# Gated graph layer: chunk 7 split into high and low parts as well, on seven half buffers, with three of the nodes' high parts in the last block's place of other tiles

**Trace summary.** How to read it: one execution, slowest core, us unless ns; L and a number is a source line. 1 busy time by engine, 2 the same in 40 slices (tenths; PEclk the granted TensorE clock), 3 DMA queues, 4 the chain that set the end, 5 groups by cost and what they waited for, 6 DMA issues and landing times.

```text
span 1864.9 us, 28483 instructions
## 1 busy us (share of the span) xinstructions
PE 1802.2 (97%) x9192; PEld 1456.1 (78%) x9192; DVE 1684.7 (90%) x2719; ACT 1367.5 (73%) x1681; POOL 0.8 (0%) x7
## 2 busy tenths in 40 slices
PE   8999999999689999999999999999999999999997
PEld 3666655666489999999788888888888888888875
DVE  2788868888899999995999999999999999999997
ACT  2767658777698888886777777777777777777774
POOL 0000000000000000000000000000000000000000
PEclk9999999999889999999999999999999999999999
DMA  9977767788535555555999999999999999999992
GB/s 385 370 273 254 279 238 280 281 307 325 193 128 190 187 191 186 186 193 184 339 345 348 346 355 347 348 346 353 347 348 347 353 346 348 347 347 346 357 352 104
DMA packets 76957, 545.48 MB, mean 293 GB/s; under 512 B 8672, under 2 KB 8672, under 8 KB 11232
## 3 DMA queue, kind: packets, MB, share of 16 engines
q1 hardware_dynamic: 76896, 544.64, 79.8%
HBM read 542.51 MB, written 2.10 MB: 292 GB/s over the span
## 4 chain that ended last, share of the span: by engine, by line
PE 76%; DVE 14%; issue 6%; DMA 2%; ACT 2%; DVEq 0%; SPq 0%; ACTq 0%
PE acc L435 66%; PE epi L435 9%; DVE ring L1084 7%; DVE ring L1460 2%; DMA ring<-in_adj 2%; DVE work L1087 1%; PE epi L665 1%; DVE t L1090 1%; ACT adj_hi L981 0%; DVE lifted L1087 0%; DVE stats L1104 0%; DVE adj_lo L1084 0%; DVE sc L1084 0%; DMA ring<-in_adj_rows 0%; DVE mv L1107 0%
## 5 line engine op out<-in xcount | busy, mean ns | idle before, releaser
L1084 DVE TENSOR_TENSOR adj_lo<-ring,adj_hi 128x1024 fp32r<-128x1024 f32 x794 | 921.8, 1220 | 66.5 <-ACT adj_hi L981 60.8
L981 ACT ACTIVATE adj_hi<-ring 128x1024 fp32r<-128x1024 f32 x794 | 779.1, 1048 | 68.8 <-PE acc L435 38.0
L435 PE MATMUL acc<-adj_hi,value_hi 128*128 128x512 f32 x1280 | 508.4, 397 | 4.4 <-DVE adj_lo L1084 4.4
L435 PE MATMUL acc<-adj_hi,value_lo 128*128 128x512 f32 x1280 | 499.5, 390 | 0.0
L435 PE MATMUL acc<-adj_lo,value_hi 128*128 128x512 f32 x1280 | 499.3, 390 | 0.0
L435 PEld LDWEIGHTS acc<-adj_hi,value_hi 128*128 128x128 f32 x1280 | 240.9, 188 | 58.3 <-issue 7.3
L435 PEld LDWEIGHTS acc<-adj_lo,value_hi 128*128 128x128 f32 x1280 | 240.8, 188 | 52.5 <-issue 3.4
L435 PEld LDWEIGHTS acc<-adj_hi,value_lo 128*128 128x128 f32 x1280 | 240.5, 188 | 50.8
L910 ACT ACTIVATE ring<-ring,minus_max 128x2048 f32<-128x2048 f32 x64 | 128.4, 2006 | 30.5 <-DVE minus_max L1460 29.5
L1084 DVE TENSOR_TENSOR ring<-ring,xT 128x1536 f32<-128x1536 f32 (+2 forms) x65 | 146.5, 2254 | 2.9 <-ACT work L920 2.0
L435 PE MATMUL acc<-x_gru,pair 128*128 128x128 f32 x1024 | 125.8, 278 | 13.4 <-ACT pair L939 13.3
(11 more groups left out here) (213 smaller groups left out, 2042.5 us busy)
## 6 DMA issues: line engine op xcount, KB each, us to landing
ring<-in_adj SPq DMA_DIRECT2D x448, 1024.0 KB, 4.8
ring<-in_adj_rows SPq DMA_DIRECT2D x64, 1024.0 KB, 5.2
x_in<-in_x_nodes SPq DMA_DIRECT2D x8, 256.0 KB, 14.2
out<-x_gru SPq DMA_DIRECT2D x8, 256.0 KB, 5.4
xT<-in_x_feats SPq DMA_DIRECT2D x1, 1792.0 KB, 23.4
w<-in_weights SPq DMA_DIRECT2D x1, 704.0 KB, 10.8
w<-in_weights SPq DMA_DIRECT2D x1, 384.0 KB, 23.9
brow<-in_rows SPq DMA_DIRECT2D x1, 320.0 KB, 13.0
```

Source lines behind the costliest of these rows:

```text
L435: return nc.tensor.matmul(o, lhsT, rhs, start=start, stop=stop)
L981: nc.scalar.activation(adj_hi[hi_buffer(p, c, h)][:, :, :], ring[:, c, part, :], ACT.Copy).then_inc(hi_ready, 1)
L1084: return v.tensor_tensor(o, a, b, op)
```

**Timings so far.**

| what | us |
|---|---|
| median of 3 runs (lowest to highest) | 1869.38 (1867.65 to 1871.86) |
| the profiled execution: its time | 1866.66 |
| the profiled execution: its span | 1864.9 |
| busy over the span: PE, DVE, ACT | 1802.2, 1684.7, 1367.5 |
| window 137.60 to 169.20, one block of the gated layer: PE, DVE, ACT busy | 31.60, 27.21, 22.11 |
| window 45.00 to 74.40, block 1: PE, DVE, ACT busy | 29.40, 22.91, 20.54 |

**Task.**

```python
def _L0_gnn_ref(states, adj, ...):
    agg = adj @ states                      # 4096 x 4096 times 4096 x 128, fp32
    msg = relu(agg @ W_msg.T + b_msg)
    return _gru_cell(msg, states, W_ih, W_hh, b_ih, b_hh)
x = _layernorm(x + _L0_gnn_ref(x, adj, ...))
x = _layernorm(x + _L1_gnn_ref(x, adj, ...))   # hyperbolic layer
x = _layernorm(x + _L2_gnn_ref(x, adj, ...))   # attention
x = _layernorm(x + _L3_gnn_ref(x, ..., adj, adj, ...))   # five aggregations with MLPs
```

**Patch.** Chunk 7 of blocks 1 to 7 of the gated layer is split like chunks 1 to 6. It is rounded on ScalarE after chunk 6 and subtracted on VectorE after chunk 6, each ahead of the next block's chunk 1. The ring of half buffers `adj_hi` of this layer grows from 6 to 7, in the same area `work`, so the four `x_hi` tiles behind them become two; three others are laid over the places that block 7's results take in `lifted`, `top_part` and `x_gru`. Block 0 makes one more `x_hi` and `x_lo`.

```diff
-HALF_QT, HI_BUFS, GRU_HI_BUFS = QT // 2, 10, 6
+HALF_QT, HI_BUFS, GRU_HI_BUFS = QT // 2, 10, 7
-WHOLE_CHUNKS = {GRU: (0, 7), HYPER: (0, 1, 7)}
+WHOLE_CHUNKS = {GRU: (0,), HYPER: (0, 1, 7)}
         x_hi = [over(f"x_hi{i}", work_at + gru_spare + i * 4 * BW, QT, F)
-                for i in range(len(split_chunks(GRU)) - 2)]
+                for i in range(2)]
+        x_hi += [over(f"x_hi_{name}", at + (CHUNKS - 1) * 4 * BW, QT, F)
+                 for name, at in (("lifted", lifted_at), ("top", top_part_at), ("gru", x_gru_at))]
 # ScalarE, gru(b)
                 round_at(5)
                 round_at(6)
+                round_at(7)
                 if ahead:
                     round_at(1)
 # VectorE, gru(b)
                 subtract_at(b, 6, splitting)
+                subtract_at(b, 7, splitting)
                 if ahead:
                     subtract_at(b, 1, splitting)
                 gru_norm(b)
```

**Forecast.** The prediction took TensorE to bound the gated layer, busy all 31.60 us of a block. Seven blocks gaining 0.71 us make 5.0, less 0.5 is 4.5, so 1864.9 us, with a range from 1862.4 to 1868.4.

**After the run.** Run time stayed within half a per cent, up by 0.34%.

| what | us |
|---|---|
| before, median of 7 runs (lowest to highest) | 1869.38 (1867.65 to 1871.86) |
| after, median of 7 runs (lowest to highest) | 1874.84 (1872.52 to 1878.56) |
| ratio after to before, 95% interval | 1.0034 (1.0024 to 1.0044) |
| the profiled execution after: its time, its span | 1873.78, 1871.7 |

The kernel became slower, by 0.34% in the ratio; the medians lie 5.5 us apart, where 4.5 us less was forecast.

The account below looks back on a forecast made before the run.

Parts of the forecast that it names:

- the later layers only start earlier: Layers behind the gated layer: they were said only to start earlier, with no term of their own in the sum.
- A split chunk saves 0.71 us of TensorE: Gated layer, TensorE: a split chunk takes 2.74 us, a whole one 3.45, so splitting chunk 7 saves 0.71 per block.
- VectorE's two halves more nearly use up the slack, with a stall near 0.1 us per block: Gated layer: 2.36 us more VectorE work per block starts the norm 1.31 later, using `gru_msg`'s 2.0 us slack almost exactly.
- Seven blocks gain alike: Gated layer: 0.71 us off each of seven blocks makes 5.0 us, less 0.5, a gain of 4.5.
- The way to the other side: Gated layer: norm's 1.31 us delay reaches TensorE fully against 0.71 won per block, 4.2 us more; slower by over 0.2%: 0.08.

**Why the prediction was wrong.**

**The main cause.** The change put 45 TensorE instructions ahead of the attention layer's loop. From there its 1,605 instructions no longer stay on the engine for the jump back, and TensorE stands still for its code at both jumps, 5.0 and 5.6 us, 10.5 us in all in the trace. VectorE bounds that layer, and the stops reach the time through it: its waits for ScalarE, which waits for TensorE, grew from 0.9 to 10.0 us. The kernel before, with nothing changed but 45 idle instructions on TensorE, took 9.4 us more (1878.31 against 1868.92), with the same breaks and the same 59 packets on the instruction queue (loads of code) instead of 41. The changed kernel with its loop moved on by 75 instructions had 41 packets, no break, and 1867.52 us against 1868.20 of the kernel before.

The Trainium skill (Runtime: NRT & Kernel Launch, section Instruction fetch mechanics) says that TensorE holds 2,048 instructions, refilled in blocks of 256, and that a taken jump out of the window has to wait for its target. The packets agree with the blocks: 41 of them for 10,538 instructions. The same section also speaks of a window of two blocks; the loop before, 1,605 instructions long, jumped back without a break, so here the measurement decides for more than two. 2,048 instructions are eight blocks; the loop that lay over eight was loaded again, so no run here shows all eight in use.

**The step that failed** was the sentence that the later layers only start earlier, which put their change at nothing. They did start earlier: the last `gru_msg` of the gated layer (TensorE's first matmul of a block's epilogue, behind the next block's chunk 0) began at 259.95 us instead of 263.80. But the first matmul of the layer behind the attention began at 887.4 us instead of 880.7, so 10.5 us went in between; VectorE's longer waits in the attention (9.1 us for ScalarE, 0.9 without a named releaser) are 10.0 of them. The forecast looked only at engines, waits and buffers, and at a layer that the edit does not touch as a fixed length.

**A split chunk saves 0.71 us of TensorE:** right. The stretch with chunk 7 fell from 9.64 to 8.98 us, 0.66 less.

**VectorE's two halves more nearly use up the slack, with a stall near 0.1 us per block:** right in kind. `gru_msg` had 0.2 us of slack left. Between the second and the last `gru_msg`, six blocks, the time fell from 189.59 us (74.21 to 263.80) to 186.17 (73.78 to 259.95): 0.57 us per block where 0.64 was forecast. The rest appears behind `gru_turn`, where the 12 matmuls of chunk 5 take 2.89 us instead of 2.80 in the chain of waits.

**Seven blocks gain alike:** wrong in size. Block 1 lost 0.5 us (from 31.56 to 32.07 between the first two `gru_msg`). ScalarE waited until 64.53 us for a load of the next block's chunk, as until 64.65 before, and then the layer norm, the accumulator copy and `gru_msg` came late, the last by 0.99 us:

```profile
64.53 2.02 ACT L984 ACTIVATE adj_hi<-ring 128x1024 fp32r<-128x1024 f32 x2 [2.96 <-DMA ring<-in_adj]
...
73.78 1.12 PE L437 MATMUL epi<-agg_pair,w 128*128 128x512 f32 x2 [0.99 <-ACT agg_pair L752]
```

So the gated layer gained 2.9 us between its first and last `gru_msg` (42.65 to 263.80 before, 41.71 to 259.95 after), not 4.5.

**The way to the other side, 1873.6 us because the norm's delay of 1.31 us would reach TensorE in every block,** comes near in time, but by a mechanism that had no part in it: the gated layer's blocks became shorter, not longer.

**What stays open.** Without the stall the 2.9 us should be there at the end, and are not: the changed kernel with its attention loop moved took 0.7 us less than the kernel before (interval from 2.2 us less to 1.1 more), and when both kernels have the loop written out they took 1869.09 and 1869.16. One piece is seen: in the changed kernel, whatever was done to TensorE's loop, VectorE loses 0.1 us in each block of its own attention loop (here with TensorE's loop moved by 75 instructions),

```profile
675.84 2.83 DVE L1089 TENSOR_TENSOR ring<-ring,xT 128x2560 f32<-128x2560 f32 x1 [0.24 <-issue]
721.23 2.83 DVE L1089 TENSOR_TENSOR ring<-ring,xT 128x2560 f32<-128x2560 f32 x1 [0.24 <-issue]
```

with 0.24 us idle at its own jump back against 0.14 to 0.16 before, and its blocks follow each other in 45.39 us (675.84 to 721.23), against 45.30 before (635.13 to 680.43). That is below 1 us over the layer, and its cause was not tested. Where the rest went was not found: single profiles differ by 4.7 us between the last `gru_msg` and the same matmuls early in the attention, with the same code up to the attention's loop (339.1 us in the kernel before, 343.8 in the one that only has the attention loop written out), and by 1.9 us from the first matmul behind the attention to the end (984.2 us in the kernel before, 986.1 in the changed one with the loop moved), which hides it.

**What to carry to other kernels.**

A kernel with long loops is not edited locally: instructions added to an engine move all of that engine's code behind them, and a loop that nearly fills the engine's instruction memory can start to reload itself at each jump back. Before such a change is timed or dropped, count the packets of the instruction queue against the length of the program and look for "issue" ahead of the first instructions after a jump. If they appear, move the loop with idle instructions placed where the engine waits anyway, or shorten it, and only then judge the change. Such a stop counts only for what it makes the bounding engine wait.

**What the runs showed of the hardware.**

When TensorE's loop no longer fits, the price is not one block: 18 packets for two jumps, 9 each if shared evenly, are as many as the whole loop has and one more, and TensorE stops twice per jump (2.92 and 2.05 us at the first). The second stop stands at one place of the program in the two runs that show it: behind 11 transposes with 45 instructions added to the kernel before, behind 17 with 30, which is 15 instructions further into the loop. What the stops cost depends on the engine that bounds the layer: with 30 added instructions the same 18 packets cost 3.6 us, with 45 they cost 9.4, since some 4 us of TensorE's delay at the first jump (4.4 and 4.1) did not reach VectorE. And the waits used as idle instructions are not free: 100 of them at the start of the changed kernel kept TensorE from its first matmul until 12.55 us, where it began at 6.68 without them; 45 in the kernel before did not (6.64 us).
